# Two softmaxes divided on GpSimd ahead of the turn, block-layout loads of x and context, and each key head projected once, in a two-layer decoder on one core

**Profile.** How to read it: one execution, slowest core, us unless ns; L and a number is a source line. 1 busy time by engine, 2 the same in 40 slices (tenths; PEclk the granted TensorE clock), 3 DMA queues, 4 the chain that set the end, 5 groups by cost and what they waited for, 6 DMA issues and landing times.

```text
span 1340.1 us, 26218 instructions
## 1 busy us (share of the span) xinstructions
PE 1233.7 (92%) x9562; PEld 962.5 (72%) x9562; DVE 980.2 (73%) x2199; ACT 722.9 (54%) x2607; POOL 457.7 (34%) x581
## 2 busy tenths in 40 slices
PE   3388899999999999999999999999999999999947
PEld 2256587786868787786868777786868778786735
DVE  5545778787887878777887878778887878784433
ACT  3233548464655748464655747465655747463422
POOL 0032334433342534433342433433342433433312
PEclk8587899999999999999999999999999999999958
DMA  8600000000000000000000000000000000000000
GB/s 288 201 5 4 6 5 5 9 6 9 5 1 9 5 9 6 9 6 8 6 1 9 5 9 6 9 6 9 5 1 9 5 9 2 5 1 4 1 5 5
DMA packets 19151, 23.81 MB, mean 18 GB/s; under 512 B 4816, under 2 KB 16848, under 8 KB 19024
## 3 DMA queue, kind: packets, MB, share of 16 engines
q1 hardware_dynamic: 19024, 22.13, 5.0%
HBM read 20.03 MB, written 2.10 MB: 17 GB/s over the span
## 4 chain that ended last, share of the span: by engine, by line
PE 81%; DVE 6%; issue 2%; ACT 2%; POOL 0%; DVEq 0%; ACTq 0%
PE ps L568 24%; PE ps L596 8%; PE ps L439 7%; PE ps L445 7%; PE ps L735 6%; PE ps L455 4%; PE ps L725 4%; PE ps L465 4%; DVE probsT L1071 4%; PE ps L745 3%; PE ps L433 3%; PE ps L748 3%; PE ps L686 2%; PE ps L626 2%; PE ps L556 1%
## 5 line engine op out<-in xcount | busy, mean ns | idle before, releaser
L568 PE MATMUL ps<-wmoe,m_wx 128*128 128x384 f32 x1024 | 345.3, 491 | 1.2 <-DVE f_rmT L1247 1.1
L568 PEld LDWEIGHTS ps<-wmoe,m_wx 128*128 128x128 f32 x1024 | 193.2, 191 | 129.6 <-issue 7.5
L1071 DVE STREAM_TRANSPOSE probsT<-a_probs 32x512 f32<-32x512 f32 x320 | 224.4, 701 | 7.1 <-ACT a_probs L819 2.4
L988 POOL TENSOR_TENSOR m_wx<-m_wbc,m_xT 128x512 f32<-128x512 f32 x128 | 161.8, 1268 | 188.5 <-PE ps L568 135.9
L819 ACT ACTIVATE a_probs<-a_probs,a_nmax 128x128 f32<-128x128 f32 x512 | 197.5, 391 | 16.5 <-DVE a_nmax L1059 16.3
L1010 POOL TENSOR_TENSOR f_gu<-f_gu 128x384 f32<-128x384 f32 x96 | 94.0, 1000 | 118.8 <-ACT f_gu L909 118.8
L963 POOL TENSOR_TENSOR a_ve<-a_mv,eps 128x1 f32<-128x1 f32 x32 | 6.1, 191 | 324.6 <-DVE a_mv L1045 324.6
L596 PE MATMUL ps<-wmo,m_wbc 128*128 128x256 f32 x512 | 115.7, 379 | 0.5 <-POOL m_wbc L995 0.5
L1071 DVE STREAM_TRANSPOSE probsT<-b_probs 32x512 f32<-32x512 f32 x160 | 112.3, 702 | 2.4
L1053 DVE TENSOR_TENSOR a_probs<-ps,mask 128x512 f32<-128x512 f32 x128 | 86.1, 683 | 27.6 <-PE ps L455 27.0
L596 PEld LDWEIGHTS ps<-wmo,m_wbc 128*128 128x128 f32 x512 | 96.1, 190 | 13.2 <-POOL m_wbc L995 0.7
(11 more groups left out here) (249 smaller groups left out, 2320.6 us busy)
## 6 DMA issues: line engine op xcount, KB each, us to landing
wmoe<-in_moe_qkv SPq DMA_DIRECT2D x8, 768.0 KB, 9.8
a_xin<-in_x SPq DMA_DIRECT2D x16, 128.0 KB, 2.1
a_cx<-in_ctx SPq DMA_DIRECT2D x16, 128.0 KB, 2.0
wmo<-in_moe_o SPq DMA_DIRECT2D x1, 2048.0 KB, 20.8
out<-f_res SPq DMA_DIRECT2D x16, 128.0 KB, 1.7
wgu<-in_f_gu SPq DMA_DIRECT2D x1, 1408.0 KB, 8.3
wqkv<-in_w_qkv SPq DMA_DIRECT2D x1, 768.0 KB, 4.7
wb<-in_f_b SPq DMA_DIRECT2D x1, 704.0 KB, 10.0
```

The lines of the kernel that those rows point to most:

```text
L568: mm = nc.tensor.matmul(b[:, 0:3 * H0], M.wx[:, n % RING, j * P:(j + 1) * P], wmoe[:, c, G * g + j, :], start=(n == 0 and j == 0), stop=(n ...
L988: nc.gpsimd.tensor_tensor(M.wx[:, n % RING, :].rearrange("p (j t) -> p j t", j=G), M.wbc[:, g, :].rearrange("p (j t) -> p j t", j=G), M.xT ...
L1071: v = nc.vector.transpose(probsT[cols, :, :].rearrange("p g (h q) -> p (g h) q", q=P)[:, :, rows], S.probs[rows, :, :].rearrange("p g (h k ...
```

**Old kernel.**

| what | before |
|---|---|
| time, median of 3 runs (lowest to highest) | 1343.81 us (1342.85 to 1343.94) |
| the profiled execution: time, span | 1341.93 us, 1340.1 us |
| mean granted TensorE clock | 0.957 |
| TensorE busy | 1233.7 us (92%) |
| VectorE busy | 980.2 us (73%) |
| ScalarE busy | 722.9 us (54%) |
| GpSimd busy | 457.7 us (34%) |
| TensorE busy in 0 to 70 us, 1250 to 1300, 1300 to 1340 | 24.61, 33.12, 28.39 us |
| DMA | 19151 packets, 23.81 MB |
| chain of waits that ended last | TensorE 81%, VectorE 6%, ScalarE 2%, issue 2% |

**Computes.**

```python
def softmax_attention(q, k, v):               # 16 heads of 16, causal
    scores = jnp.einsum('bhqd,bhkd->bhqk', q, k) / math.sqrt(Hd)
    attn = jax.nn.softmax(scores + causal, axis=-1)
    return jnp.einsum('bhqk,bhkd->bhqd', attn, v)

x = _layernorm(x + _L0_attn_ref(x, ...))      # softmax attention, then @ w_out      stage A
x = _layernorm(x + _L0_xattn_ref(x, ctx, ctx))# softmax attention on raw x and ctx   stage A
x = _layernorm(x + _L0_ffn_ref(x, ...))       # 16 experts, one attention head       stage M
x = _layernorm(x + _L1_attn_ref(x, ...))      # 16 query heads on 4 key/value heads  stage B
x = _layernorm(x + _L1_xattn_ref(x, ctx, ctx, mask, ...))  # relu features, linear   stages C, B
x = _layernorm(x + _L1_ffn_ref(x, ...))       # gated, with 8 low-rank experts       stage F
```

**Change tried.**

- The quotient: `A rr0` and `B rr` now invert the sums of one quarter of the heads at a time (four small reciprocals), and a new GpSimd step, `A pn` and `B pn`, multiplies that quarter of the probabilities, 128x512, in place. The turn of the probabilities waits for this. The turned sums (`A rT`, `B rT`), their copies and the multiplication behind the value product are gone; ScalarE copies the product out of PSUM (`A oc0`, `B oc`).
- x and context: besides the plain loads, each is loaded a second time with its 32x32 blocks already in transposed places, in four loads of runs of 128 bytes, and VectorE turns within the blocks (`A xt`, `A ct`). The TensorE turns `A xT0` and `A cT` and the ScalarE copies behind them are gone.
- Stage B's keys: query heads are loaded in another order, so that one 128-column block of keys serves both halves of the queries; `B k` projects 128 columns instead of 256, and the loads of `wqk1` and `wo1` come in pieces.
- The reciprocals of `A rr1` and `M rs` no longer block VectorE at once; the wait stands where the value is read.
- The tables: a head for the first periods, the repeated table for periods 7 to 17, and a tail; the steps within a period and the PSUM banks are placed anew.

```diff
+FROM, TO = 7, 18
+HEAD_PE = """
+A0 q@7 | A0 v@6 | A0 k@3 | A0 sc0@7526 | A0 pv0@2 | A0 pj@2 | A0 xT@3 | A0 sc1@7403 | A0 pv1@6 | A0 oT@5 | A1 q@7
...
 ORDER_PE = """
-M6 e.1 | M6 e.2 | M6 e.3 | M6 e.4 | B7 rT@7 | B7 pv@5 | M6 e.5 | B7 pj@5 | M6 e.6 | M6 e.7 | A5 rT@5 | A5 pv0@4
-B7 xT4@3 | M6 qkT@6 | A5 pj@1 | B7 q4@7 | M6 s@0 | B7 fq@4367 | C6 k@2 | M6 pT@3 | A5 xT@0 | B7 nd@5 | M6 ao@6
...
+M6 e.1 | M6 e.2 | M6 e.3 | M6 e.4 | B7 pv@5 | M6 e.5 | B7 pj@4 | M6 e.6 | M6 e.7 | A5 pv0@2 | B7 xT4@5 | M6 qkT@7
+A5 pj@2 | B7 q4@5 | C6 k@1 | B7 fq@2506 | M6 s@2 | A5 xT@3 | B7 nd@6 | M6 pT@5 | A5 sc1@7403 | M6 ao@5 | B7 oT@2
...
 ORDER_POOL = """
-M6 wa.0 | M6 wa.1 | M6 wa.2 | M6 wa.3 | B7 xb | B7 n4 | M6 n | C6 vm | A5 n1 | A4 xb | F7 h.0 | M5 rn | A4 vc | F7 h.1
-F7 h.2 | F7 h.3 | F7 h.4 | F7 h.5 | M5 wx.0 | M5 wx.1 | M5 wx.2 | M5 wx.3 | M5 wx.4 | M5 wx.5 | M5 wx.6 | F7 n
-M5 wx.7 | B6 n3 | A4 n0
+B7 n3 | A5 n0 | B7 xb | M6 wa.0 | M6 wa.1 | M6 wa.2 | M6 wa.3 | C6 vm | B7 n4 | M6 n | A5 n1 | A4 vc | F7 h.0 | M5 rn
+F7 h.1 | F7 h.2 | F7 h.3 | F7 h.4 | F7 h.5 | M5 wx.0 | M5 wx.1 | B6 pn.0 | B6 pn.1 | M5 wx.2 | B6 pn.2 | B6 pn.3
+M5 wx.3 | A4 pn.0 | M5 wx.4 | A4 pn.1 | A4 pn.2 | M5 wx.5 | A4 pn.3 | F7 n | M5 wx.6 | M5 wx.7 | A4 xb
...
+        def quadrants(t, i):
+            return seq(t, i).rearrange("(a j) (c b n) -> b j c a n", a=G, b=G, n=32)
+        def blocks(t, b):
+            return t[32 * b:32 * b + 32, :].rearrange("j (c a n) -> j c a n", c=KC, a=G)
...
+                for b in range(G):
+                    load(blocks(A.xq, b), quadrants(x, 0)[b, :, :, :, :], A.xq_ld)
+                load(wqkv0[:, :, :], w_qkv0.rearrange("(c p) n -> p c n", p=P), w_a0)
+                for b in range(G):
+                    load(blocks(A.cq, b), quadrants(ctx_in, 0)[b, :, :, :, :], A.cq_ld)
                 load(A.xin[:, :], seq(x, 0), A.x_ld)
-                load(wqkv0[:, :, :], w_qkv0.rearrange("(c p) n -> p c n", p=P), w_a0)
...
+                def a_quadrants():
+                    if A.turn:
+                        sp.wait_ge(A.xT0_sb, nth(A.xT0_sb, 0))
+                        for b in range(G):
+                            load(blocks(A.xq, b), quadrants(x, A.turn)[b, :, :, :, :], A.xq_ld)
+                        sp.wait_ge(A.cT_sb, nth(A.cT_sb, 0))
+                        for b in range(G):
+                            load(blocks(A.cq, b), quadrants(ctx_in, A.turn)[b, :, :, :, :], A.cq_ld)
...
                 def b_k():
-                    rows_projected(opened("B k", B.k_sb, 1), wqk1, D, B.xT, B.k_ps)
+                    projected_rows(opened("B k", B.k_sb, 1), wqk1, D, 1, B.xT, B.k_ps)
...
-                    scores(B, "B sc", 0, lambda r, c: B.kT[r, c, :])
-
-                def b_rep():
-                    pe.wait_ge(B.rep_sb, nth(B.rep_sb, 1))
-                    turned(opened("B rT", B.repT_sb, 1), B.rep, B.repT_ps)
+                    scores(B, "B sc", 0, lambda r, c: B.kT[r, 0, :])
...
+                def probs_averaged(S, j):
+                    pool.wait_ge(S.rsum_sb, nth(S.rsum_sb, j + 1))
+                    p = S.probs[:, j, :].rearrange("p (c e k) -> p c e k", c=KC, e=2)
+                    r = S.rsum[:, :].rearrange("p (c g e) -> p c g e", c=KC, g=G)[:, :, j, :]
+                    nc.gpsimd.tensor_tensor(p, p, r.unsqueeze(3).broadcast_to([P, KC, 2, P]), ALU.mult).then_inc(S.prob_n, 1)
...
                 def probs_turned(S, k, half):
-                    dve.wait_ge(S.prob, nth(S.prob, G * (k + 1)))
+                    if k:
+                        dve.wait_ge(S.prob, nth(S.prob, G * (k + 1)))
+                    else:
+                        dve.wait_ge(S.prob_n, nth(S.prob_n, G))
...
-                def sums_spread(S, k):
-                    dve.wait_ge(S.prob, nth(S.prob, G * (k + 1)))
-                    then(nc.vector.reciprocal(S.rsum[:, :], S.rsum[:, :]))
-                    nc.vector.tensor_copy(heads(S.rep[:, :]), S.rsum[:, :].unsqueeze(2).broadcast_to([P, NH, HD])).then_inc(S.rep_sb, 1)
-
-                def averaged(S, src):
-                    dve.wait_ge(S.repT_sb, nth(S.repT_sb, 1))
-                    dve.wait_ge(S.pv_ps, nth(S.pv_ps, 1))
-                    nc.vector.tensor_tensor(S.oT[:, :, :], two(src), S.repT[:, :, :], ALU.mult).then_inc(S.oT_sb, 1)
+                def sums_inverted(S, j):
+                    dve.wait_ge(S.prob, nth(S.prob, j + 1))
+                    r = S.rsum[:, :].rearrange("p (c g e) -> p c g e", c=KC, g=G)[:, :, j, :]
+                    nc.vector.reciprocal(r, r).then_inc(S.rsum_sb, 1)
+
+                def a_x0_turned():
+                    if A.turn:
+                        dve.wait_ge(A.score_ps, nth(A.score_ps, -G))
+                    dve.wait_ge(A.xq_ld, nth(A.xq_ld, 16 * G))
+                    nc.vector.transpose(flat(A.xT), A.xq[:, :]).then_inc(A.xT0_sb, 1)
```

More of the change, by code:

```diff
@@ new lines @@
+C6 kv@3 | B6 xT@6 | F7 b.2@0 | B6 q@7 | F7 b.3@2 | B6 v@0 | A5 pv1@6 | B6 k@1 | A5 oT@5 | F7 rT@6 | A4 q@7 | A4 v@6
+F7 l.0@0 | F7 l.1@1 | F7 l.2@4 | A4 k@3 | B6 sc@5107 | M5 xT@4 | F7 b.4@6 | F7 l.3@3 | M5 lg@4 | F7 b.5@5 | F7 d.0@14
+F7 d.1 | F7 d.2 | M5 wT@6 | F7 l.4@2 | F7 l.5@5 | M5 wb@6230 | F7 d.3 | F7 d.4 | F7 d.5 | A4 sc0@7526 | M5 e.0@3
+F7 z
+"""
+TAIL_PE = """
+M12 e.1 | M12 e.2 | M12 e.3 | M12 e.4 | B11 pv@5 | M12 e.5 | B11 pj@4 | M12 e.6 | M12 e.7 | A13 pv0@2 | B11 xT4@5
+M12 qkT@7 | A13 pj@2 | B11 q4@5 | C12 k@1 | B11 fq@2506 | M12 s@2 | A13 xT@3 | B11 nd@6 | M12 pT@5 | A13 sc1@7403
@@ new lines @@
+M12 ao@5 | B11 oT@2 | C12 v@6 | B11 pj4@7 | M12 o.0@4 | M12 o.1 | M12 o.2 | M12 o.3 | C12 fk@3175 | F11 xT@2
+F11 r@64 | F11 b.0@2 | F11 b.1@5 | C12 kv@3 | B12 xT@6 | F11 b.2@0 | B12 q@7 | F11 b.3@2 | B12 v@0 | A13 pv1@6
+B12 k@1 | A13 oT@5 | F11 rT@6 | A14 q@7 | A14 v@6 | F11 l.0@0 | F11 l.1@1 | F11 l.2@4 | A14 k@3 | B12 sc@5107
+M13 xT@4 | F11 b.4@6 | F11 l.3@3 | M13 lg@4 | F11 b.5@5 | F11 d.0@14 | F11 d.1 | F11 d.2 | M13 wT@6 | F11 l.4@2
+F11 l.5@5 | M13 wb@6230 | F11 d.3 | F11 d.4 | F11 d.5 | A14 sc0@7526 | M13 e.0@3 | F11 z | M13 e.1 | M13 e.2 | M13 e.3
@@ new lines @@
+F12 b.5@5 | F12 d.0@14 | F12 d.1 | F12 d.2 | M14 wT@6 | F12 l.4@2 | F12 l.5@5 | M14 wb@6230 | F12 d.3 | F12 d.4
+F12 d.5 | A15 sc0@7526 | M14 e.0@3 | F12 z | M14 e.1 | M14 e.2 | M14 e.3 | M14 e.4 | B13 pv@5 | M14 e.5 | B13 pj@4
+M14 e.6 | M14 e.7 | A15 pv0@2 | B13 xT4@5 | M14 qkT@7 | A15 pj@2 | B13 q4@5 | C14 k@1 | B13 fq@2506 | M14 s@2
+A15 xT@3 | B13 nd@6 | M14 pT@5 | A15 sc1@7403 | M14 ao@5 | B13 oT@2 | C14 v@6 | B13 pj4@7 | M14 o.0@4 | M14 o.1
+M14 o.2 | M14 o.3 | C14 fk@3175 | F13 xT@2 | F13 r@64 | F13 b.0@2 | F13 b.1@5 | C14 kv@3 | B14 xT@6 | F13 b.2@0
@@ new lines @@
+F15 d.1 | F15 d.2 | F15 l.4@2 | F15 l.5@5 | F15 d.3 | F15 d.4 | F15 d.5 | F15 z
+"""
+HEAD_ACT = """
+A0 q | A0 k | A0 ex0.0 | A0 ex0.1 | A0 ex0.2 | A0 ex0.3 | A0 oc0 | A0 qx | A0 ex1.0 | A0 ex1.1 | A0 ex1.2 | A0 ex1.3
+A0 oc | A1 q | A1 k | M0 sq | M0 xc | M0 gx | M0 wt | M0 wc.0 | M0 wc.1 | M0 wc.2 | A1 ex0.0 | A1 ex0.1 | A1 ex0.2
+A1 ex0.3 | M0 wc.3 | M0 qc | A1 oc0 | M0 qkc | M0 ex | A1 qx | M0 pc | M0 ac | C0 k | A1 ex1.0 | A1 ex1.1 | A1 ex1.2
+A1 ex1.3 | C0 fr.0 | C0 fr.1 | C0 fr.2 | C0 fr.3 | B0 xc | B0 qs | A1 oc | B0 k | A2 q | A2 k | M1 sq | M1 xc
@@ L49 @@
+B0 ex.0 | M1 gx | M1 wt
 """
 ORDER_ACT = """
[L51 to L54, removed]
@@ new lines @@
+M5 sq | M5 xc | B6 ex.0 | M5 gx | F7 b.3 | F7 b.4 | F7 b.5 | M5 wt | F7 s.3 | F7 s.4 | F7 s.5
+"""
+TAIL_ACT = """
+M12 wc.0 | M12 wc.1 | M12 wc.2 | B11 ex.1 | B11 ex.2 | B11 ex.3 | A13 ex0.0 | A13 ex0.1 | A13 ex0.2 | A13 ex0.3
+B11 oc | M12 wc.3 | M12 qc | A13 oc0 | B11 xc4 | B11 q4 | M12 qkc | B11 fr.0 | B11 fr.1 | B11 fr.2 | B11 fr.3 | M12 ex
+A13 qx | M12 pc | M12 ac | B11 oc4 | C12 k | A13 ex1.0 | A13 ex1.1 | A13 ex1.2 | A13 ex1.3 | F11 xc | C12 fr.0
+C12 fr.1 | C12 fr.2 | C12 fr.3 | F11 rx | B12 xc | F11 b.0 | F11 b.1 | F11 b.2 | B12 qs | A13 oc | B12 k | F11 rc
@@ new lines @@
+A14 q | F11 s.0 | A14 k | F11 s.1 | F11 s.2 | M13 sq | M13 xc | B12 ex.0 | M13 gx | F11 b.3 | F11 b.4 | F11 b.5
+M13 wt | F11 s.3 | F11 s.4 | F11 s.5 | M13 wc.0 | M13 wc.1 | M13 wc.2 | B12 ex.1 | B12 ex.2 | B12 ex.3 | A14 ex0.0
+A14 ex0.1 | A14 ex0.2 | A14 ex0.3 | B12 oc | M13 wc.3 | M13 qc | A14 oc0 | B12 xc4 | B12 q4 | M13 qkc | B12 fr.0
+B12 fr.1 | B12 fr.2 | B12 fr.3 | M13 ex | A14 qx | M13 pc | M13 ac | B12 oc4 | C13 k | A14 ex1.0 | A14 ex1.1
+A14 ex1.2 | A14 ex1.3 | F12 xc | C13 fr.0 | C13 fr.1 | C13 fr.2 | C13 fr.3 | F12 rx | B13 xc | F12 b.0 | F12 b.1
@@ new lines @@
+B15 ex.0 | F14 b.3 | F14 b.4 | F14 b.5 | F14 s.3 | F14 s.4 | F14 s.5 | B15 ex.1 | B15 ex.2 | B15 ex.3 | B15 oc
+B15 xc4 | B15 q4 | B15 fr.0 | B15 fr.1 | B15 fr.2 | B15 fr.3 | B15 oc4 | F15 xc | F15 rx | F15 b.0 | F15 b.1 | F15 b.2
+F15 rc | F15 s.0 | F15 s.1 | F15 s.2 | F15 b.3 | F15 b.4 | F15 b.5 | F15 s.3 | F15 s.4 | F15 s.5
+"""
+HEAD_DVE = """
+A0 xt | A0 ct | A0 va | A0 mk0.0 | A0 mx0.0 | A0 mk0.1 | A0 mk0.2 | A0 mx0.1 | A0 mk0.3 | A0 mx0.2 | A0 mx0.3 | A1 xt
```

(118 more changed lines are left out.)

137 lines of the change are left out of this document (88 added, 49 removed).

**Predicted.** The prediction took TensorE to bound the kernel, busy 79.10 us of 80 in the steady part. Removing 35.4 us of its work, with nothing added for GpSimd, gave 1343.8 - 35.4 = 1308.4 us; predicted 1308, range 1297 to 1322.

**Effect.** The kernel now needs 2.5% more time.

The changed kernel takes 1376.68 us (median of 4 runs, 1374.41 to 1377.03) against 1343.33 us; the ratio is 1.0247, 95% interval 1.0234 to 1.0260. That is 33 us slower, where 35 us faster was forecast. The profiled execution, the shortest of the four, has a span of 1372.6 us, 32.5 us more than before.

A forecast was written before the change was run, and what follows sets the result against it.

The forecast's parts named there:

- 5 us either way for the head: First 70 us: x and context loads come in 128-byte pieces while DMA is not idle; 5 us left either way.
- 162 us more work: GpSimd: eight more 512-column products a turn at 1268 ns, 10.1 us a turn; TensorE would have other stages' work.
- the strongest to the other side: TensorE waiting in full for three new GpSimd products every turn: 61 us back, 1369 us; slower by over 0.2% had 0.04.
- 35.4 us: TensorE: busy time of removed turns of x and context, turned sums and two of eight projections, all counted as saved.
- What leaves TensorE's stream leaves the time, as long as the others keep up: Stretch of 290 to 370 us: TensorE busy 79.10 us of 80, so work removed from it shortens the time.

**Why the prediction was wrong.**

**The main cause was not in the sum at all.** The change makes VectorE turn x and context, and puts the turn of the second sequence ahead of the first sequence's softmax sums. In the head (the first periods, with few sequences in flight) its loads stand behind the weights in SyncE's list, so VectorE, which works in order, sat idle for 18.3 us with ready work behind it. With the two steps moved behind the first sequence's norm the kernel took 1355.7 us instead of 1376.7; with their loads issued ahead of the weights instead, 1355.8. Either way 21 of the 33 us are gone. The prediction did see that DMA is loaded in the first 70 us, and allowed "5 us either way for the head": that allowance was the step that failed. It named the size of the pieces, 128 bytes, and had no term for what stands ahead of them in SyncE's list and what stands behind their reader in VectorE's. Both tables are part of the change. The Trainium skill, DMA: Bandwidth & Descriptors, section "Queues, rings and completion order", says that each DMA engine takes the descriptors of a ring in order. The trace agrees with that rule, which can account for the smaller part of the delay: a load of 128 KB issued just ahead of the pieces took 6.9 us to land, and VectorE's wait ended 4 us after the last piece of x was issued, where the median piece takes 2.2. The larger part is SyncE's own list: it issued the pieces at 35.5 us, and at 12.5 us where they stood ahead of the weights.

**The products on GpSimd were not free.** The prediction counted 162 us more work on an engine that was idle for most of its time, and nothing of it in the sum: the values would come later, but TensorE would have other stages' work to run. That is its second failed step. GpSimd's busy total in fact grew by only 128 us (457.7 to 585.6), as one product took 1043 ns and not 1268. But with the products cut to 8 of 128 keys the kernel took 18.3 us less, and 13.8 less where the two block turns were moved as well. The way was not the one named as the strongest to the other side, the experts' inputs: over the steady turns TensorE had no wait for those. In the head the softmax chain is bare: four products in a row held up the first turn of the probabilities by 4 us, and with the block turns moved by 1.2 us. Cutting the products brought the first store forward by 6.9 us (4.8 with the move) and the 13 steady turns by 8.0: 0.3 to 0.4 us a turn, in which a wait of 0.3 us at a value product went, and two falls of TensorE's clock fewer (1 instead of 3) at 1.6 us each.

**What left TensorE's stream was worth less than its rows.** The prediction summed the busy time of the rows, 35.4 us, and took all of it as time. That is its third failed step. A row's busy time counts the end of each product, which overlaps the start of the next. Before the change, in a steady turn:

```profile
355.25 0.38 PE L433 MATMUL ps<-cst,a_qo 128*128 128x128 f32 x2
355.46 0.38 PE L433 MATMUL ps<-cst,a_xin 128*128 128x128 f32 x2
355.68 0.38 PE L433 MATMUL ps<-cst,a_cx 128*128 128x128 f32 x2
355.90 0.60 PE L712 MATMUL ps<-cst,f_rm 128*128 128x128 f32 x4
```

The turn of x is shown 0.38 us long, but the next group starts 0.22 us after it. From start to start the removed steps come to about 1.5 us a turn (0.22 for x, 0.22 for context, 0.31 for each of the turned sums, 0.4 to 0.5 for the keys), 24 us in 16 turns and not 35.4. Half of the key projection, taken out of the kernel before by itself, gave 5.7 us where its share of the row is 9.4. The Trainium skill, Perfetto Trace Analysis, section "Identifying the Most-Contended Engine", calls the matmul busy share no good measure of how close a kernel is to its limit, "because pipelined PE instructions look smaller in the trace". This trace agrees that the busy time misleads, but here it errs to the other side: the group is shown 0.38 us long and takes 0.22 us.

**And the rest turned into waits and longer products.** "What leaves TensorE's stream leaves the time, as long as the others keep up": they did not quite. TensorE's work between two dependent steps is what covers ScalarE's copies and VectorE's routing. The waits of a steady turn grew from 0.8 us (two of about 0.4) to 1.75 us (0.54, 0.47, 0.43 and 0.31), some 1 us of the 1.5. TensorE's busy time of a turn fell by 0.9 us only (74.70 to 73.80), so products that stayed took some 0.6 us more from start to start in the new order. Together that gives the whole saving back, and the plain turn stayed at 75.7 us. Giving one score product another PSUM bank and moving one turn ahead removed two of these waits, and others of 0.42 and 0.41 us appeared further on, with 75.68 us a turn as before. So taking waits away by the order of TensorE's own steps did not shorten this turn, and which chain across turns holds it is open. Also, TensorE's granted clock now falls to half for 3.4 us in three of the 13 turns, which makes each of them 1.6 us longer. Its cause was not isolated. Each of the three starts 2.7 to 3.0 us behind the wait of 0.55 us, but every turn has that wait, and with that wait moved away the fall still came, in four turns of 13 and behind the wait of 0.43 us that stood there instead. In the profiled executions it came in one turn of 13 in both kernels with small products, in three to five in the four with full ones, and in none where TensorE's table was the one before the change.

**The account.** With the move of the two turns and the small products together the kernel takes 1341.9 us, ratio 0.9995 (0.9985 to 1.0004) to the kernel before. So the head's order and the products account for the whole net loss, and what is left of the change, small products included, brings nothing that can be measured: 2.9 us in 13 turns and 1.5 in the head, given back in the end of the run. Those 4.5 us in the end (5.0 in the changed kernel) stood in every variant of the changed kernel and were not tested. An estimated 1.6 of them go with the fall of the clock for 3.4 us that each of these variants has behind the 14th store, and the kernel before has not; for the rest, the new tail table is a candidate, not shown.

**What to carry to other kernels.**

When a step moves to an engine that works in order, find the first time that its input can be there, in the head above all, and read what stands behind it in the table: ready work behind a late load costs the whole wait. Price what leaves a pipelined engine by start to start on the timeline, never by the busy sum of a row, and then ask what that work was covering. An idle share of 66%, GpSimd's here, says nothing of a new step that lies within a chain.

**What the runs showed of the hardware.**

- One issue of a 512 KB load held SyncE for 14.1 us at 17.4 us, behind 8 MB of weight loads issued from 12.0 us on; most others take 0.4 to 0.7 us. The kernel before has the same, 14.2 us. Everything later in SyncE's list was late by that.
- A GpSimd product of 128x512 in place with a broadcast column took 1043 ns, against 1269 ns for the product of the same size whose second input is a block of 128 columns repeated four times, which I had used as its price (1268 ns before).
- A 32x32-block turn of 128x256 takes VectorE 0.45 us, and four small reciprocals of 4 columns take 0.33 us in a row.
- A fall of TensorE's granted clock to half for 3.4 us, in a stream of small products, costs 1.6 us (77.3 us a turn against 75.7): groups of eight row-tiled products that start 0.22 us apart are 0.42 us apart in it.
